# Depthwise conv and mixture of experts on eight cores: three patch buffers for four, 240 kept conv columns for 208

### Which function is being tuned?

```python
N, C, H, W = (32, 256, 56, 56); COUT = 256; E = 4; D = 64
y = conv_general_dilated(x, dw_w, (1, 1), padding=((1, 1), (1, 1)), feature_group_count=C)  # 3x3 depthwise
y = relu(_batchnorm(y, bn1_scale, bn1_bias))          # statistics over N, H, W
q = einsum('nchw,dc->ndhw', y, proj_w) + proj_b
dist2 = |q|^2 + |prototypes|^2 - 2 q.prototypes
weights = softmax(-abs(gamma) * dist2, axis=1)        # over the 4 experts
expert_out = einsum('nchw,eoc->neohw', y, expert_w)
mixed = einsum('neohw,nehw->nohw', expert_out, weights)
out = relu(_batchnorm(mixed, bn2_scale, bn2_bias) + x)
```

### What was edited?

The first stage has three patch buffers instead of four, so a buffer serves every third pair. The space goes to the kept columns: 240 of the 1568 columns of a channel stay on chip, and 1328 are stored. The second stage has 99 units as before; the 16 transfers of kept columns are 960 KB each instead of 832 KB, and 15 units instead of 13 read from them. At the start, the halo of pair 2 is loaded ahead and that of pair 3 is not.

```diff
-X_SLOTS, STAGE_SLOTS = 4, 4
+X_SLOTS, STAGE_SLOTS = 3, 4
...
-KEPT = 208
+KEPT = 240
 KEPT_FIRST = 96
 SENT = COLS - KEPT
...
             for p in range(AHEAD):
                 copy_below(p)
-                load_halo(p + AHEAD)
+                if p + AHEAD < X_SLOTS:
+                    load_halo(p + AHEAD)
```

### What did one profiled run look like?

The page is one execution under the profiler, slowest core; times in us unless marked ns, Lnnn a source line. Parts: engine busy times, 40 slices in busy tenths (PEclk is TensorE's granted clock), DMA queues, the critical chain, the costliest instruction groups (busy, mean ns, idle before and its releaser), DMA issues.

```text
span 1254.5 us, 17759 instructions; the slowest of 8 cores (1233.6 to 1254.5 us)
## 1 busy us (share of the span) xinstructions
PE 1008.1 (80%) x6364; PEld 741.8 (59%) x6364; DVE 996.6 (79%) x2053; ACT 851.1 (68%) x756; POOL 512.2 (41%) x648
## 2 busy tenths in 40 slices
PE   3766666766666667677659999999999999999877
PEld 1323232323323223233339999999999999999834
DVE  6877778777777777777866777779988888989996
ACT  4878888777778787788865555555655555666435
POOL 5877878777777787787810000000000000000065
PEclk9989999898888998898979999999999999999979
DMA  6999999999999999999978999986666666666457
GB/s 198 334 324 322 331 327 328 336 315 301 313 308 315 319 316 303 314 320 326 343 255 242 277 266 269 262 249 222 221 221 226 217 223 226 228 227 227 156 203 306
DMA packets 113942, 345.54 MB, mean 275 GB/s; under 512 B 39008, under 2 KB 58848, under 8 KB 105664
## 3 DMA queue, kind: packets, MB, share of 16 engines
q1 hardware_dynamic: 97040, 338.52, 80.8%
q0 software_dynamic: 15872, 5.61, 2.6%
q10 hardware_dynamic: 944, 0.29, 0.1%
HBM read 228.56 MB, written 115.61 MB: 274 GB/s over the span
## 4 chain that ended last, share of the span: by engine, by line
PE 47%; DMA 37%; ACT 8%; DVE 4%; issue 2%; POOL 1%; ACTq 0%; SPq 0%; DVEq 0%; POOLq 0%
PE psum L488 34%; DMA taps_x_kept_then_mixture<-in_x 30%; PE psum L456 10%; ACT taps_x_kept_then_mixture L570 6%; DMA n_conv_then_y_then_x_own<-conv_scratch 6%; DMA taps_x_kept_then_mixture<-in_x_last_col 1%; PE psum L508 1%; PE psum L520 1%; ACT n_conv_then_y_then_x_own L615 1%; ACT n_conv_then_y_then_x_own L598 1%; POOL taps_x_kept_then_mixture L324 1%; DVE taps_x_kept_then_mixture L811 1%; PE psum L426 0%; DVE stats L785 0%; POOL taps_x_kept_then_mixture L317 0%
## 5 line engine op out<-in xcount | busy, mean ns | idle before, releaser
L456 PE MATMUL psum<-taps_x_kept_then_mixture 128*64 128x392 f32 x2048 | 415.7, 553 | 200.8 <-ACT taps_x_kept_then_mixture L570 182.2
L488 PE MATMUL psum<-xperts_projection_linear,n_conv_then_y_then_x_own 128*128 128x196 f32 x3136 | 529.6, 332 | 9.0 <-ACT n_conv_then_y_then_x_own L615 8.4
L488 PEld LDWEIGHTS psum<-xperts_projection_linear,n_conv_then_y_then_x_own 128*128 128x128 f32 x3136 | 523.3, 191 | 15.1 <-ACT n_conv_then_y_then_x_own L615 11.5
L456 PEld LDWEIGHTS psum<-taps_x_kept_then_mixture 128*64 128x64 f32 x2048 | 179.5, 151 | 400.0 <-issue 395.7
L570 ACT ACTIVATE taps_x_kept_then_mixture<-taps_x_kept_then_mixture 16x2688 f32<-16x2688 f32 x128 | 312.5, 2441 | 113.0 <-DMA taps_x_kept_then_mixture<-in_x 112.7
L699 DVE COPY taps_x_kept_then_mixture<-taps_x_kept_then_mixture 32x2688 f32<-32x2688 f32 x128 | 200.4, 1567 | 125.9 <-DMA taps_x_kept_then_mixture<-in_x 125.3
L737 DVE BATCH_NORM_STATS2 ept_and_stats_then_x_own<-n_conv_then_y_then_x_own 128x6 f32<-128x392 f32 x512 | 252.4, 556 | 12.1 <-ACT n_conv_then_y_then_x_own L598 8.1
L615 ACT ACTIVATE n_conv_then_y_then_x_own<-n_conv_then_y_then_x_own,affine 128x1024 f32<-128x1024 f32 (+1 forms) x198 | 232.2, 1220 | 16.4 <-DMA n_conv_then_y_then_x_own<-conv_scratch 16.1
L553 POOL TENSOR_TENSOR ept_and_stats_then_x_own<-ept_and_stats_then_x_own,affine 128x1568 f32<-128x1568 f32 (+2 forms) x5 | 14.1, 2850 | 559.8 <-DVE shift_rest L838 559.8
L317 POOL DMA_DIRECT2D taps_x_kept_then_mixture<-in_x x248 | 232.8, 943 | 0.3 <-issue 0.3
L598 ACT ACTIVATE n_conv_then_y_then_x_own<-psum 128x1568 f32<-128x1568 f32 x128 | 186.0, 1453 | 8.3 <-PE psum L456 8.3
(11 more groups left out here) (113 smaller groups left out, 460.7 us busy)
## 6 DMA issues: line engine op xcount, KB each, us to landing
taps_x_kept_then_mixture<-in_x SPq DMA_DIRECT2D x128, 784.0 KB, 13.7
conv_scratch<-n_conv_then_y_then_x_own SPq DMA_DIRECT2D x128, 680.0 KB, 12.9
n_conv_then_y_then_x_own<-conv_scratch SPq DMA_DIRECT2D x84, 1024.0 KB, 6.4
n_conv_then_y_then_x_own<-conv_of_last_columns SPq DMA_DIRECT2D x13, 1024.0 KB, 5.7
out<-taps_x_kept_then_mixture SPq DMA_DIRECT2D x15, 784.0 KB, 4.0
conv_of_last_columns<-taps_x_kept_then_mixture SPq DMA_DIRECT2D x12, 832.0 KB, 10.3
ept_and_stats_then_x_own<-in_x_own SPq DMA_DIRECT2D x7, 784.0 KB, 7.6
taps_x_kept_then_mixture<-in_x POOLq DMA_DIRECT2D x248, 18.0 KB, 6.4
```

What stands on the lines that cost most here:

```text
L456: done = nc.tensor.matmul(psum[p % 2][h * POS:(h + 1) * POS, j * BANK:j * BANK + SUB], taps_at[:, block % 2, 2 * (p % BLOCK_PAIRS) + h, :] ...
L488: done = nc.tensor.matmul(unit_psum(u)[:, t, 0:COLUMNS], y[:, u % CV_SLOTS, g, t * P:(t + 1) * P], weights[:, g, :], start=g == 0, stop=g ...
```

### How fast was the old version?

| what | us |
|---|---|
| median of 3 runs | 1262.18 (1260.47 to 1270.26) |
| the profiled execution | 1256.38 |
| its span, slowest core | 1254.5 |
| PE busy | 1008.1 |
| DVE busy | 996.6 |
| ACT busy | 851.1 |
| POOL busy | 512.2 |

### Did it help?

New time over old: 1.0686, so slower.

The changed kernel takes 1348.04 us (median of 4 runs, 1344.16 to 1353.27) against 1261.66 us: 1.0686 of the time before, 95% interval 1.0656 to 1.0716, 86 us slower. The prediction had the direction, but not the size, and its range ended at 1315 us.

What follows compares the result with a forecast made beforehand. Patch transfers were taken to bound the first stage; with three buffers the corner lap would add 46 us, of which half, less a little saved traffic, gives +20 us: 1282 us, range 1253 to 1315.

Steps and rivals of the forecast that it cites:

- The patches still keep the DMA engines filled with three buffers, as the lap leaves about 9 us for a patch in flight: First stage, three buffers: of a 15 us lap, copy 2.45 and conv 2.85 leave about 9 us for the patch.
- The kept columns cost nothing later and save at most 7 us: Each pair's store loses 32 columns, 1.1% of traffic: at most 7 us saved in first stage, nothing counted in second.
- A corner lap of 16.1 us, from 5.8 us to the last corner issue, 7.4 us to land and 2.85 us of conv: First stage, corners issued by GpSimd: 16.1 us, hidden below 20 us with four buffers, not below 15 us with three.
- Half of the 46 us comes back, since corners land sooner and the eviction comes earlier: First stage: DMA gaps and earlier eviction halve the +46 us; less a little saved traffic, +20 us.
- 5.0 us a pair before: First stage before the change: 40 patches land in 200 us, 5.0 us a channel pair.
- 0.37 us ahead of its discount: First stage: the corners' lap, 16.1 / 3 = 5.4 us a pair, costs 0.37 us more, +46 us over 125 pairs, before halving.

### Why was the prediction wrong?

The main cause of the 86 us is the path of the small corner transfers, not that of the patches and not the kept columns. The corners are pieces of a patch's halo, 3 to 18 KB each. GpSimd issues them into a buffer only after the last conv of that buffer has been evicted and its kept columns copied, and the last of them takes about 7 us to land. This way round one buffer, from conv to conv, is called its lap. With four buffers the lap had four pairs of time, with three it paces the first stage. Four patch buffers with the corners issued one pair later are as slow as three buffers, 1348.85 us and a ratio of 1.0719; three buffers with the corners issued at the end of the conv, and TensorE's waits filled with matmuls of no use, have 0.9949 of the time before.

Point by point:

- *The patches still keep the DMA engines filled with three buffers, as the lap leaves about 9 us for a patch in flight*: right where the conv runs at the high clock (and 15 - 2.45 - 2.85 is 9.7 us). With the corners issued at the end of the conv and the waits filled, the DMA engines are busy throughout at 8.5 us a patch; in the changed kernel itself their share is 0.83, because the corners hold the convs, and so the next loads, back.
- *The kept columns cost nothing later and save at most 7 us*: right, and the saving does not show in the changed kernel. Three buffers with 208 columns take 1344.65 us (1.068), with 240 columns 1348.04 us (1.0686); the second stage takes 532.4 us against 535.1.
- *A corner lap of 16.1 us, from 5.8 us to the last corner issue, 7.4 us to land and 2.85 us of conv*: the lap was the right one, and its length nearly right at 16.67 us, but by errors that cancel. The last corner issue came after 3.6 us; the landing took 7.6 us in that lap; the conv took 5.33 us.
- *Half of the 46 us comes back, since corners land sooner and the eviction comes earlier*: this step failed, and nothing came off the lap. The eviction did come earlier, by the 1.1 us that it had waited behind a copy, and the issue of the last row took GpSimd 0.55 us in place of 1.80; together these are about the 5.8 - 3.6 = 2.2 us. But the conv gave back 5.33 - 2.85 = 2.5 us. And the corners hardly landed sooner, 6.9 us against 7.4 in the median, although the DMA share of the first stage fell from 0.98 to 0.83. The DMA engines did get gaps, but not while the corners were in flight.
- *5.0 us a pair before*: a miss that matters. The convs of before run from 19.1 to 640.6 us, 4.86 us a pair; after, from 18.7 to 736.4 us, 5.61 us. So 0.75 us a pair is lost, where the prediction had 0.37 us ahead of its discount. Of the difference, 0.14 us is the pair of before, 0.19 us the longer lap (16.67 / 3 = 5.56 against 5.37), and the rest lies outside the lap shown.

Why the gaps did not help the corners is seen in three stretches of one lap of the changed kernel: the slow conv, then its eviction and the issues, then the last corner in flight (PE, PEld, DVE, ACT, POOL busy, then granted clock, DMA share, GB/s).

```profile
308.27:313.74 5.47, 5.34 (x18) 2.33 (x20) 3.92 (x8) 2.70 (x2) 3.98 (x5) 0.53 0.95 374
313.74:317.33 3.59, 2.81 (x32) 1.10 (x28) 3.49 (x6) 3.57 (x2) 2.02 (x4) 1.00 0.57 90
317.33:324.93 7.60, 3.05 (x32) 1.43 (x32) 3.94 (x7) 5.65 (x6) 4.20 (x7) 0.92 0.92 320
```

The gap, a DMA share of 0.57, lies ahead of the last corner issue. SyncE issues two patches and a store from 313.75 us on, and the corner is then in flight at a share of 0.92 and 320 GB/s, beside 0.98 and 314 GB/s in the kernel before. In the next lap the two shares are 0.33 and 0.91. A sign of it could be read before: in the first 40 us of the kernel before, where a patch landed after 8.4 us, three last corner transfers already took 5.3 to 6.9 us.

Within the lap, the term of the sum that was mis-sized is the conv. It was taken from a lap in which it ran at 2.4 GHz, although the chain of before goes on to a conv of 4.56 us. In the changed kernel a conv that has waited 4.41 us for its corners runs at the low level, 1.2 GHz, for most of its length (the granted clock of its stretch is 0.53), and it lies in the lap: each wait lengthens the lap that causes the wait. Eight useless matmuls ahead of each conv raised the mean granted clock between 200 and 600 us from 0.84 and 0.81 to 0.95 and 0.98 and brought the time to 1300.61 us, a ratio of 1.0333. In the kernel before the same matmuls raised it to 0.99 and changed nothing (1.0017): there the DMA engines paced the stage, and a slow conv was hidden.

The Trainium skill says, on its page "TensorE: Matmul & The Clock Gate", section "HAM oscillation — how this bites in real kernels", that a loop whose matmuls wait for a transfer lets the clock fall to half, so that the next group starts cold, each time again. The trace agrees: 4.41 us idle, then 5.33 us for a conv that takes 2.85 us at the high level.

The two remedies overlap, as both shorten the same lap, and only down to the time that the DMA engines need: corners issued at the end of the conv give back 5.0 points of the 6.9, filled waits 3.5, both 7.4, which is below the kernel before. With early corners alone 1.8% stays lost; filled waits shorten the corners' lap and, by the faster conv, that of the patch, so it stays open which of the two held it. What part of the last half per cent is the spared traffic was not isolated.

### What carries over to other kernels?

When a ring of buffers gets shorter, follow every path that refills a buffer, not only the largest transfer: the smallest ones may start last, here after the eviction and a copy, and their landing time need not shrink with the load, here 6.9 us against 7.4. Where a wait makes gaps on the DMA engines, look at what lies in flight during the gaps. Price an operation inside such a lap as it runs after the wait that the lap makes, not as it runs when busy. And before a buffer is given up, look whether the late issue can be moved: with the corners issued at the end of the conv and TensorE kept busy, three buffers did as well as four (0.9949).

### What did the runs show of the hardware?

- The median landing time of the small transfers that GpSimd issues hardly follows the length of the patch queue: with the patches' own landing down from 14.1 to 8.5 us, the last corner's went from 7.4 us (5.9 to 8.9) to 6.9 us (3.1 to 8.3). The Trainium skill's page "DMA: Bandwidth & Descriptors", section "Queues, rings and completion order", says that each DMA engine takes turns between the queues that have work; a small transfer on a queue of its own then does not stand behind all of another queue. These medians agree with that; they don't show the turns.
- Work without any use made a kernel faster: eight extra matmuls ahead of each conv took the time from 1.0686 to 1.0333 of before, with the granted clock up; where the DMA engines paced the stage, the same matmuls gave nothing (1.0017).
